# Linear attention stage: weight quantiser run two tasks side by side, first tiles loaded ahead of the constants

**Profile.** How to read it: one execution, slowest core, us unless ns; L and a number is a source line. 1 busy time by engine, 2 the same in 40 slices (tenths; PEclk the granted TensorE clock), 3 DMA queues, 4 the chain that set the end, 5 groups by cost and what they waited for, 6 DMA issues and landing times.

```text
span 2383.9 us, 44093 instructions; the slowest of 8 cores (2370.6 to 2383.9 us)
## 1 busy us (share of the span) xinstructions
PE 2033.6 (85%) x15343; PEld 1112.1 (47%) x15424; DVE 1696.8 (71%) x2335; ACT 1215.3 (51%) x1637; POOL 33.0 (1%) x45
## 2 busy tenths in 40 slices
PE   2577777777468999999779999999997789999998
PEld 1455555555224555555434555455433345555554
DVE  5889989888427888887645666666657567777775
ACT  2577778787312222222228999999982122222221
POOL 1000000000000000000100000000000000000000
PEclk9889999999789999999989999999999899999999
DMA  7433333332560111111660010000064601111111
GB/s 173 133 111 116 109 127 118 118 112 96 175 211 32 63 63 62 63 63 45 133 128 7 5 19 10 10 10 2 2 230 151 220 24 54 50 49 51 50 40 50
DMA packets 86996, 195.87 MB, mean 82 GB/s; under 512 B 23544, under 2 KB 29048, under 8 KB 86784
## 3 DMA queue, kind: packets, MB, share of 16 engines
q1 hardware_dynamic: 62576, 180.45, 22.3%
q0 software_dynamic: 24208, 12.61, 4.4%
HBM read 150.57 MB, written 55.05 MB: 86 GB/s over the span
## 4 chain that ended last, share of the span: by engine, by line
PE 66%; DVE 17%; issue 9%; DMA 3%; ACT 2%; SPq 2%; DVEq 1%; ACTq 0%
PE PS L882 24%; PE PS L898 12%; PE PS L1004 11%; PE PS L1005 6%; PE PS L996 5%; DVE a_qd L1550 3%; DVE a_st L1539 2%; DVE qcol L1529 2%; PE PS L864 2%; DMA f_xi<-xa_scr 1%; PE PS L1117 1%; DVE a_st L1542 1%; PE PS L681 1%; PE PS L779 1%; DMA f_xi<-xb_scr 1%
## 5 line engine op out<-in xcount | busy, mean ns | idle before, releaser
L882 PE MATMUL PS<-f_wg,f_xqt 128*128 128x512 bf16 (+1 forms) x1536 | 551.3, 367 | 40.3 <-ACT f_xqt L1380 29.1
L882 PE MATMUL PS<-f_wu,f_xqt 128*128 128x512 bf16 (+1 forms) x1536 | 549.0, 366 | 0.0
L1450 ACT ACTIVATE b_p<-PS 128x1024 bf16<-128x1024 f32 x512 | 505.4, 1025 | 52.4 <-PE PS L996 39.3
L1398 ACT ACTIVATE f_sil<-PS 128x512 bf16<-128x512 f32 x192 | 107.8, 562 | 491.2 <-PE PS L882 491.2
L898 PE MATMUL PS<-f_wdn,f_hqt 128*128 128x512 bf16 x1408 | 310.5, 380 | 4.9 <-ACT f_hqt L1389 4.9
L1844 DVE TENSOR_TENSOR f_h<-PS,f_sil 128x512 bf16<-128x512 f32 x192 | 124.2, 647 | 254.0 <-ACT f_sil L1398 237.3
L1004 PE MATMUL PS<-b_p,b_v 64*128 64x512 bf16 x1024 | 289.6, 378 | 6.8 <-PE PS L1005 4.9
L1005 PE MATMUL PS<-b_p,b_v 64*128 64x512 bf16 x1024 | 291.4, 380 | 0.0
L882 PEld LDWEIGHTS PS<-f_wg,f_xqt 128*128 128x128 bf16 x1536 | 152.1, 99 | 198.3 <-issue 52.8
L882 PEld LDWEIGHTS PS<-f_wu,f_xqt 128*128 128x128 bf16 x1536 | 152.0, 99 | 154.7 <-issue 8.7
L1389 ACT COPY f_hqt<-PS 128x1024 bf16<-128x1024 bf16 (+1 forms) x96 | 86.6, 942 | 260.4 <-PE PS L864 260.4
(11 more groups left out here) (200 smaller groups left out, 3392.0 us busy)
## 6 DMA issues: line engine op xcount, KB each, us to landing
a_st<-wg SPq DMA_DIRECT2D x22, 512.0 KB, 4.9
a_st<-wu SPq DMA_DIRECT2D x22, 512.0 KB, 3.9
f_wdn<-wdq_scr SPq DMA_DIRECT2D x4, 2816.0 KB, 20.3
f_wg<-wgq_scr SPq DMA_DIRECT2D x10, 1024.0 KB, 16.5
f_wu<-wuq_scr SPq DMA_DIRECT2D x10, 1024.0 KB, 16.9
a_x<-x SPq DMA_DIRECT2D x16, 512.0 KB, 3.9
xa_scr<-a_x SPq DMA_DIRECT2D x16, 512.0 KB, 4.6
a_st<-wd SPq DMA_DIRECT2D x16, 512.0 KB, 4.0
```

What stands on the lines that cost most here:

```text
L882: i = pe.matmul(m.bankf(b + w, ncols), m.fXQT[:, kc * 128:(kc + 1) * 128], W[:].rearrange("p (r q) -> p r q", q=D)[:, 4 * nch:4 * nch + nc ...
L1398: ac.activation(out=m.fSIL[:, (nch % 2) * 512:(nch % 2) * 512 + ncols], in_=m.bankf(2 * (nch % 2), ncols), func=AF.Silu).then_inc(S["g_sil ...
L1450: ac.activation(out=m.bP[s % 8][:], in_=m.pairf(2 * (s % 2)), func=AF.Exp, scale=0.125).then_inc(S["b_exp"], 1)
```

**Starting point.**

| | before |
|---|---|
| median time, three runs | 2386.66 us |
| profiled execution, its own time | 2385.47 us |
| span of the slowest core in it | 2383.9 us |
| busy shares: PE, DVE, ACT | 85%, 71%, 51% |
| DVE busy, PE busy, ACT busy in the 230 us from 330 to 560 | 205.80, 174.44, 182.02 us |
| idle ahead of the six quantiser passes, 40 to 640 us, all six lines added | 29.7 us |
| last constant landed (c_rot) | 18.4 us |
| first DVE work on an input tile | 21.06 us |
| DVE waits for the decay masks of ACT until | 27.84 us |
| last residual of the linear attention stage on DVE | 621.9 us |

**Reference program.**

```python
def fp4_quant_dequant(x):
    xb = x.reshape(shape[:-1] + (shape[-1] // 16, 16))
    scale = jnp.max(jnp.abs(xb), axis=-1, keepdims=True) / 6.0
    scale = jnp.maximum(scale, jnp.float32(1e-12))
    xn = xb / scale
    idx = jnp.searchsorted(_MID, jnp.abs(xn))
    q = _GRID[idx] * jnp.sign(xn) * scale
...
x = x + _L0_attn_a_ref(_layernorm(x), W_write, W_read, W_beta, decay)   # linear attention
x = x + _L0_ffn_ref(_layernorm(x), w_gate, w_up, w_down)
x = x + _L0_attn_b_ref(_layernorm(x), Wqkv, Wo)                         # softmax attention
x = x + _L0_ffn_ref(_layernorm(x), w_gate, w_up, w_down)
```

**Change tried.** The first two weight tiles and the first input tile are issued ahead of the nine constants on the sync queue. The quantiser's body moves to a generator of one task; two neighbouring tasks advance together, one pass of each at a time, and the count of passes per beat stays as it is (two passes are issued at every second step). Each pass now waits for its own predecessor by number, not for the last marked instruction. The even task has its scratch columns at 0, the odd one at 64. The wait at the end of a task for its own last pass is replaced by one in the second pass of task i, for task i - 2.

```diff
     def mark(self, instr):
         instr.then_inc(self.sem, 1)
         self.n += 1
+        return self.n
+
+    def upto(self, n):
+        self.eng.wait_ge(self.sem, n)
...
 def sync_program(sp, m):
     S = m.S
-    for name, shape, dt_ in CONST_SPECS:
-        if not name.startswith("rope"):
-            sp.dma_start(out=m.CST[name][:], in_=m.consts_d[name]).then_inc(S["const_in"], 16)
     sync_attn_a(sp, m)
...
     load_w(0)
+    load_w(1)
     load_x(0)
-    load_w(1)
+    for name, shape, dt_ in CONST_SPECS:
+        if not name.startswith("rope"):
+            sp.dma_start(out=m.CST[name][:], in_=m.consts_d[name]).then_inc(S["const_in"], 16)
     load_w(2)
...
+def dve_quant_task(v, m, own, i):
...
+    at = 64 * (i % 2)
+    amax, sc, inv = QC[:, at:at + nb], QC[:, 176 + at:176 + at + nb], QC[:, 352 + at:352 + at + nb]
...
+    v.wait_ge(S["q_in%d" % (i % 4)], 16 * (i // 4 + 1))
+    n = own.mark(v.tensor_reduce(...))
+    yield
+    if i >= 2:
+        v.wait_ge(S["q_done"], i - 1)
+    own.upto(n)
+    n = own.mark(v.tensor_scalar(out=sc, ...))
+    yield
+    own.upto(n)
+    n = own.mark(v.reciprocal(out=inv, in_=sc))
+    yield
+    own.upto(n)
+    n = own.mark(v.scalar_tensor_tensor(out=src3, ...))
+    yield
+    own.upto(n)
+    n = own.mark(v.tensor_scalar(out=srcf.bitcast(I32), ...))
+    yield
...
+    own.upto(n)
+    v.scalar_tensor_tensor(out=dst..., in0=src3, scalar=P63, in1=sc3, ...).then_inc(S["q_done"], 1)
+    yield
...
 def dve_quant_weights(v, m, own):
...
-        v.wait_ge(S["q_done"], i + 1)
-        yield
+    for i in range(0, NQ, 2):
+        for _ in zip(dve_quant_task(v, m, own, i), dve_quant_task(v, m, own, i + 1)):
+            yield
+            yield
...
-    stats(0)
     for _ in range(5):
         next(quant)
+    stats(0)
     v.wait_ge(S["wt_pe"], 1)
```

More of the change, by code:

```diff
@@ L1515, in row_stats @@
     own.sync()
-def dve_quant_weights(v, m, own):
[L1520 to L1530, removed]
-        yield
[L1532 to L1551, removed]
-        v.wait_ge(S["q_done"], i + 1)
-        yield
@@ new lines, in dve_quant_task @@
+def dve_quant_task(v, m, own, i):
+    S, QC = m.S, m.QCOL
+    F = m.qtasks()[i][1]
+    nb = F // 16
+    srcf, dst = m.aST[i % 4][:, 0:F], m.aQD[i % 3][:, 0:F]
+    at = 64 * (i % 2)
+    amax, sc, inv = QC[:, at:at + nb], QC[:, 176 + at:176 + at + nb], QC[:, 352 + at:352 + at + nb]
+    inv3 = inv.rearrange("p (b o) -> p b o", o=1).broadcast_to((128, nb, 16))
+    sc3 = sc.rearrange("p (b o) -> p b o", o=1).broadcast_to((128, nb, 16))
+    src3 = srcf.rearrange("p (b k) -> p b k", k=16)
+    v.wait_ge(S["q_in%d" % (i % 4)], 16 * (i // 4 + 1))
+    n = own.mark(v.tensor_reduce(out=amax.rearrange("p (b o) -> p b o", o=1), in_=src3, axis=AX.X, op=ALU.max,
+                                 apply_absolute_value=True))
+    yield
+    if i >= 2:
+        v.wait_ge(S["q_done"], i - 1)
+    own.upto(n)
+    n = own.mark(v.tensor_scalar(out=sc, in0=amax, scalar1=6e-12, scalar2=P63 / 6.0, op0=ALU.max, op1=ALU.mult))
+    yield
[3 more added lines that the diff above has]
+    own.upto(n)
+    n = own.mark(v.scalar_tensor_tensor(out=src3, in0=src3, scalar=1.0 / P63, in1=inv3, op0=ALU.mult, op1=ALU.mult))
+    yield
+    own.upto(n)
+    n = own.mark(v.tensor_scalar(out=srcf.bitcast(I32), in0=srcf.bitcast(I32), scalar1=M45, scalar2=M45,
+                                 op0=ALU.add, op1=ALU.subtract))
+    yield
+    if i == 0:
+        v.wait_ge(S["wt_pe"], 1)
+    if i >= 3:
+        v.wait_ge(S["q_tr"], i - 2)
+    own.upto(n)
+    v.scalar_tensor_tensor(out=dst.rearrange("p (b k) -> p b k", k=16), in0=src3, scalar=P63, in1=sc3,
+                           op0=ALU.mult, op1=ALU.mult).then_inc(S["q_done"], 1)
+    yield
```

**After the run.** Change in run time: +0.38%.

The changed kernel is slower: the ratio to the kernel before is 1.0038, 95% interval 1.0026 to 1.0049, or about 9 us of 2387 us. The median of all 11 runs is 2399.43 us against 2387.24; both medians hold some executions in which one die ran at a lower clock, and the ratio leaves those out. The profiled execution took 2395.4 us, its cores 2382.7 to 2393.9 us.

A forecast was written before the change was run, and what follows sets the result against it. The prediction took VectorE to set the pace in the linear attention stage: 50 us saved there, less 20 for the other engines and 3 for late constants, about 27 us, giving 2360 us, range 2338 to 2386.

The forecast's parts named there:

- VectorE sets the pace between 330 and 560 us: Linear attention stage: VectorE busy 205.8 of 230 us, ScalarE 182.0, TensorE 174.4; waits run through the quantiser's passes.
- At most 50 us less on VectorE: Quantiser passes on VectorE: 29.7 us of idle time removed, and overlap gives another 21 us.
- some 260 junctions: Places where a quantiser pass follows its own predecessor: 0.11 us idle at each, with 0.08 us overlap possible.
- TensorE loses about three beats of slack: TensorE's transposes: even tasks end five passes later, yet only four waits, 10.4 us, were seen before.
- the sum: Whole kernel: 50 us less on VectorE, less 20 for other engines, less 3 for constants: about 27 us gained.
- The route kept for the other side: Linear attention stage: late even tasks hold TensorE, delaying Newton steps 1 to 2 us at each of 34 pairs: 2400 us.
- The other engines take 20 us of the gain: Linear attention stage: ScalarE 87% busy and Newton steps between it and TensorE keep 20 of 50 us.
- constants 3: Kernel start: constants queue behind 1.5 MB, so VectorE gets its masks some 3 us later than 27.84 us.

The follow-up runs named there:

- the long lag: Changed kernel with TensorE's transposes, ScalarE's copy and the store planned four beats after a task's sixth pass instead of two: ratio 0.9943 to the kernel before.

**Why the prediction was wrong.**

**The main cause of the outcome.** The change took the waits out of VectorE's quantiser and paid with the lead that VectorE had over TensorE's fixed plan, by which each quantised task is transposed two beats after the beat in which its last pass is counted (13 beats make a round of one tile). The even task of each pair now ends in the beat for which the plan counts it, five passes later than before; TensorE has only two beats left, waits at the transposes for 44.2 us in 16 places (10.4 us in 4 before), and holds up the Newton products, logits and projections that stand behind them in its order. VectorE then waits for those. With the transposes merely planned two beats later, the same kernel took 0.9943 of the time before instead of 1.0038, 23 us less, and the waits fell to 5.5 us. That the later place is no gain in itself is shown too: in the kernel before it changed nothing clear of the interval (1.0009). The other half of the change, the tiles loaded ahead of the constants, has a smaller share, not clear in the time: with the constants first again the changed kernel took 1.0011, its interval 0.9995 to 1.0028 against 1.0026 to 1.0049. The gain was there at first, 10 us at the sixth and still at the tenth of 16 tiles; why it went only after that stays open. In the last rounds TensorE stood at the transposes for 5.06 us, where it had stood for 1.11 before, and on the core looked at its granted clock was 0.50 for the 8 us behind.

**VectorE sets the pace between 330 and 560 us.** Right for the kernel before: putting its transposes two beats later changed nothing (1.0009), and in its chain the costliest line of work there was the quantiser's last pass, 11.3%, with TensorE's costliest at 3.7%. It no longer holds after the change: the three costliest are TensorE's, 12.5, 8.3 and 8.2%, and that pass has 4.1%.

**At most 50 us less on VectorE: some 260 junctions, 0.11 us of wait and 0.08 us of overlap each.** The first part was right: the idle time ahead of the six passes fell from 29.7 to 0.5 us. The second is seen in pairs of rows, where two passes of 1.22 us take 2.35 us. The Trainium skill, page "VectorE: DVE Perf Modes", section "The DRAIN you can't avoid", says that a semaphore after each of eight chained copies costs nothing extra. Here it did cost where the very next instruction waited for it: that one started 0.10 to 0.17 us after the end of the one ahead, an instruction without such a wait 0.08 us before it.

**TensorE loses about three beats of slack, but it waited only 10.4 us before.** This is the step that failed. The even task of a pair ends five passes later, at 1.6 passes a beat; the prediction named that loss and even its place, and put its price at nothing within the sum, because the waits ahead of the change were short. Short waits showed that the slack sufficed, not that it was spare. With the five-pass head start taken out of the kernel before and nothing else changed, the waits grew to 82.9 us and the kernel took 51 us longer. The route kept for the other side, 1 to 2 us at each of 34 pairs and 2400 us, was the one that happened, in fewer places: 16 waits of 2.8 us on average. That its 2400 us came so near is partly luck, as neither the count nor the size of the waits was right.

**The other engines take 20 us of the gain, constants 3, sum 27.** The 20 us were an allowance with no row under it. With the transposes two beats later the pairs gave 13.6 us; with the passes also spread one by one over the beats 26 us, at 2359.96 us. So the sum described a kernel that keeps both the lead and the spacing, not this one, and that 2360 us were forecast for this one doesn't bear out the 20. That the change issues two passes together at every second step was read in the diff and given no price; undone, with the long lag, it was worth 0.5%. The decay masks, for which VectorE waits at the start, came 4.3 us late (26.1 to 30.4 us by the medians of the cores), close to the 3 forecast. With the constants first again the stage ended 3.4 us earlier.

**What the nine microseconds are made of.** The median core's stage ends 3.5 us later, and its span is 2.7 us longer (2382.3 to 2385.0 us). The time is that of the slowest core, which went from 2383.9 to 2393.9 us: on that core the stage ended at 637.9 us, 10 us behind the others. Its clock from 40 to 560 us was like that of another that ended at 627.7 (0.91 on both). It isn't one bad core: in seven executions of the change like the profiled one the slowest core was core 7 three times and another four times, on average 9 us behind the median core. In eleven of the kernel before, on another occasion, it was 5 us behind. By that some half of the loss is that the cores differ more, and why they do stays open.

The Trainium skill, page "Perfetto Trace Analysis", section "Optimization Strategies", advises to work on the engines that keep TensorE waiting. The traces agree with the direction: the line to look at after such a change was TensorE's wait at the transposes, 44.2 us, not VectorE's idle time, which had gone as meant.

**What to carry to other kernels.**

When a change interleaves two tasks on one engine, the first of them always ends later. Find every consumer that has a fixed place in another engine's order and move that place by the same amount. A short wait at a consumer says nothing of how much of the slack ahead of it is spare: count the beats between the producer's last pass and the consumer's place, before and after. And keep the interleaved passes spread as they were; here, with the later transposes, two at once brought 13.6 us and one by one 26.

**What was not expected of the hardware.**

A wait on VectorE for its own last instruction costs some 0.19 us a time (0.11 us after the end against 0.08 us before it); 260 of them hid in a stage in which the engine seemed 89% busy. And loads ahead of the constants brought VectorE's first work forward by 15.7 us, while the work that needs ScalarE's masks came 4.3 us later: on the same queue they pushed the last constant from 18.4 to 23.3 us (on the slowest core of each), and the two engines that need it started by as much later.

A wait on TensorE can cost more than its length. After 5.06 us of it in the last rounds, in a stretch in which TensorE was busy 0.28 of 5.00 us, the granted clock was 0.50 for the next 8 us, and eight transposes took 1.01 us in place of 0.61; in the kernel before, with 1.11 us of wait at that place, the clock was 1.00 for the 4 us behind and they took 0.61.
